# The mask of foreign edges in the attention layer: one VectorE operation and a bf16 product with the identity, instead of two bf16 products

### What does this kernel compute?

```python
m = xl[src] + xr[dst] + edge_attr @ We
m = leaky_relu(m, 0.2)
logits = m @ att
mx = segment_max(logits, dst, num_segments=n)
ex = exp(logits - mx[dst])
den = segment_sum(ex, dst, num_segments=n)
alpha = ex / (den[dst] + 1e-16)
out = segment_sum(xl[src] * alpha[:, None], dst, num_segments=n) + bias_out
```

### What was edited?

`node_max` and the exponential are as before. The mask was built in PSUM by two products: a constant -2^100 over the whole tile (`far_b` by `ones_b`), then +2^100 where the one-hot is 1 (`own_b`, the identity times 2^100, by `hot_t`). Now VectorE computes `miss = (hot_t - 1) * 2^100` into one of two bf16 buffers in `bend`, one step ahead of the product, and TensorE adds it with one product by the identity. The first product of `spreads` now stands behind the wait for `scores`.

```diff
+        miss = [m.bitcast(BF16)[:, 0:GE] for m in (spare[:, 3 * GE:3 * GE + GE // 2], k.staging[:, U * XW:U * XW + GE // 2])]
...
                 def bend(g, a):
                     wait(dve, now, in1, g, a)
                     wait(dve, now, spread, g, a, 2)
+                    wait(dve, now, onehotT_ready, g, a)
+                    nc.vector.tensor_scalar(miss[a % 2], hot_t[:, a % H, :], -1.0, BIG, ALU.add, ALU.mult)
                     nc.vector.scalar_tensor_tensor(leaky[:, a % 2, :], far_t[:, :], 0.2, far_t[:, :], ALU.mult, ALU.max)\
                         .then_inc(scores, 1)
...
                 def spreads(g, a):
                     b = a % 2
-                    nc.tensor.matmul(spread_ps[b], k.far_b[:, :], k.ones_b[:, 0:1].to_broadcast([P, GE]), start=True, stop=False)
-                    nc.tensor.matmul(spread_ps[b], k.own_b[:, :], hot_t[:, a % H, :], start=False, stop=False)
                     wait(pe, now, scores, g, a)
+                    nc.tensor.matmul(spread_ps[b], k.ident_b[:, :], miss[b], start=True, stop=False)
                     nc.tensor.matmul(spread_ps[b], att[:, :], leaky[:, b, :], start=False, stop=True).then_inc(spread, 1)
```

### Where does the old version spend its time?

One profiled execution on the slowest core, in us unless ns is written; L12 is line 12 of the kernel. 1 busy time (PEld: TensorE's weight loads), 2 busy tenths in 40 slices (PEclk: granted clock), 3 DMA queues, 4 the chain that ended last, 5 costly groups with the idle time before them and its releaser, 6 DMA issues. The chain is left out here.

```text
span 9288.4 us, 265209 instructions
## 1 busy us (share of the span) xinstructions
PE 7658.5 (82%) x54164; PEld 5553.0 (60%) x54387; DVE 6625.1 (71%) x23480; ACT 4566.3 (49%) x10047; POOL 6225.5 (67%) x6542
## 2 busy tenths in 40 slices
PE   3699999996777777777978999999995777777777
PEld 1344455554665656656965666666663666666666
DVE  6577777776666667777976777777777666666666
ACT  4266666664111111111334555666665666666666
POOL 4777777772777777774216777777763776667764
PEclk7555555557667677788989999999998999999999
DMA  6355555553433344446842222222221222222222
GB/s 190 102 142 146 146 149 152 150 150 92 112 109 112 112 114 115 115 119 183 263 131 55 56 55 55 54 54 53 52 46 37 54 51 51 51 51 51 51 51 48
DMA packets 1004337, 900.25 MB, mean 97 GB/s; under 512 B 689474, under 2 KB 748099, under 8 KB 1003590
## 3 DMA queue, kind: packets, MB, share of 16 engines
q0 software_dynamic: 243504, 526.87, 21.2%
q10 hardware_dynamic: 309878, 260.94, 10.0%
q1 hardware_dynamic: 450592, 109.24, 5.5%
HBM read 663.45 MB, written 248.90 MB: 98 GB/s over the span
## 5 line engine op out<-in xcount | busy, mean ns | idle before, releaser
L2007 POOL DMA_INDIRECT a_far<-attention_table,a_rows x1568 | 1536.9, 980 | 666.5 <-issue 491.5
L1765 POOL DMA_INDIRECT message_records<-hs,f_pos x1564 | 1516.6, 970 | 631.8 <-issue 422.9
L2263 POOL DMA_INDIRECT r_far<-node_table,r_rows x1568 | 1486.7, 948 | 631.1 <-issue 458.7
L1376 POOL DMA_INDIRECT near<-split_table,t_rows x1568 | 1514.6, 966 | 481.3 <-issue 477.2
L1849 ACT ACTIVATE f_hot_t<-banks 128x512 bf16<-128x512 bf16 x444 | 265.3, 598 | 1727.8 <-PE banks L1878 1679.9
L1889 PE MATMUL banks<-near,f_hot_t 128*128 x5292 | 540.1, 263 | 449.2 <-DVE hs L1818 443.4
L1564 PE MATMUL banks<-near,w_f 20*128 20x512 f32 x784 | 807.8, 1131 | 27.2 <-DVE list_store L1452 26.0
L1555 PE MATMUL banks<-near,t_hot 128*128 x5292 | 693.3, 304 | 164.4 <-SPq L1351 100.9
L1555 PEld LDWEIGHTS banks<-near,t_hot 128*128 128x128 bf16 x5292 | 586.0, 135 | 307.1 <-issue 223.2
L1889 PEld LDWEIGHTS banks<-near,f_hot_t 128*128 128x128 bf16 x5292 | 429.6, 117 | 548.2 <-issue 527.0
L2114 ACT ACTIVATE list_store<-banks,staging 128x512 f32<-128x512 f32 x442 | 304.0, 688 | 821.6 <-DVE staging L2071 817.0
(11 more groups left out here) (453 smaller groups left out, 19442.0 us busy)
## 6 DMA issues: line engine op xcount, KB each, us to landing
list_store<-soft_groups ACTq DMA_DIRECT2D x447, 256.0 KB
soft_groups<-near ACTq DMA_DIRECT2D x392, 256.0 KB
m_rows<-message_records SPq DMA_DIRECT2D x223, 264.0 KB
m_rows<-message_records POOLq DMA_DIRECT2D x223, 264.0 KB
near<-split_table,t_rows POOLq DMA_INDIRECT x1568
a_far<-attention_table,a_rows POOLq DMA_INDIRECT x1568
r_far<-node_table,r_rows POOLq DMA_INDIRECT x1568
message_records<-hs,f_pos POOLq DMA_INDIRECT x1564
```

The source lines that it names most:

```text
L1376: pool.indirect_dma_start(far[:, u * KG + q, :], None, k.table3[:, :], bass.IndirectOffsetOnAxis(ap=rows[:, u, q, C_SRC:C_SRC + 1].bitcast ...
L1765: pool.indirect_dma_start(k.mrec[:, :], bass.IndirectOffsetOnAxis(ap=pos[:, u, q:q + 1], axis=0), msg[:, u * KG + q, :], None)\
L2007: pool.indirect_dma_start(far[:, u, q, :], None, k.gtable[:, :], bass.IndirectOffsetOnAxis(ap=rows[:, a % R, q, C_SRC:C_SRC + 1].bitcast(I ...
L2263: pool.indirect_dma_start(far[:, u, q, 0:D], None, k.table[:, :], bass.IndirectOffsetOnAxis(ap=rows[:, a % R, q, M_DST - M_SRC:M_DST - M_S ...
```

### What were the times without the change?

| | before |
|---|---|
| median of three runs | 9290.66 us |
| profiled execution, its own time | 9289.99 us |
| its span | 9288.4 us |
| TensorE matmul busy | 7658.5 us, 82% |
| VectorE busy | 6625.1 us, 71% |
| ScalarE busy | 4566.3 us, 49% |
| GpSimd busy | 6225.5 us, 67% |
| gather of far rows in this layer, L2007 | 1568 DMAs, 1536.9 us busy, 980 ns each |

### What was predicted before the run?

The prediction took VectorE to replace TensorE as the attention loop's limit: about 0.07 us for some 90 early steps and 0.23 us for the other 350, 6 + 80 = 86 us, giving 9377 us, range 9320 to 9410 us.

### Faster or slower?

Run time went up by 1.1%.

The changed kernel takes 9392.68 us (9388.21 to 9396.02, six runs) against 9289.74 us (9287.27 to 9292.18, six runs) for the kernel before: a ratio of 1.0111, 95% interval 1.0098 to 1.0124, 103 us slower. In the profiled executions the spans are 9395.6 and 9288.4 us, 107.2 us apart.

What follows compares the result with a forecast made beforehand.

Steps and rivals of the forecast that it cites:

- the forecast 86 us: Attention loop: total predicted loss, 6 us from some 90 early steps plus 80 us from the other 350.
- VectorE takes over as the limit: Attention loop: VectorE's longer lap replaces TensorE as the limit, and a step grows by 0.19 to 0.26 us.
- VectorE's lap becomes 4.81 to 4.88 us: Attention loop: VectorE's lap of 4.52 us, read as its own work, plus 0.29 to 0.36 us for the new operation.
- Would leave TensorE 4.41 us: Attention loop: taking one mask product, 0.21 us, off TensorE's step of 4.62 us.
- VectorE's idle 0.54 us ahead of its copy of the far rows is probably issue: Attention step: this idle time counts as VectorE's own lap, not as a wait for TensorE.
- The other side: Attention loop: idle 0.54 us absorbs the operation; 350 steps shorten by up to 0.21 us, to 9220 us; chance of faster 0.07.
- Early in the loop little is lost: Early attention loop, GpSimd gathering without a pause, step 4.78 us: the longer lap costs about 0.07 us for some 90 steps.

### Why was the prediction right in its time and wrong in its parts?

The prediction named 9377 us, 9320 to 9410, and slower. The kernel takes 9392.68 us against 9289.74 us. The direction and the 103 us fit the forecast 86 us; the parts don't.

- **The main cause of the measured outcome was not in the prediction.** 68 of the 107 us between the two profiled spans arise in the relation loop of the next layer. The change adds 12 VectorE instructions ahead of it, and with that a jump back to the start of its loop has 8 instead of 20 instructions to run before VectorE stands still for the next packet of code: it goes on 5.5 us after the jump in both kernels, but 12 instructions further back, and a turn takes 39.83 instead of 38.58 us. With 12 one-column memsets put ahead of that loop in the kernel before, and nothing else, it took 9349.92 us against 9281.68 us; with 116 put there in the changed kernel, so that with the change's 12 the code lies 128 instructions further on, it took 9318.48 us, and that loop was back at 2123 us. The Trainium skill says in "Runtime: NRT & Kernel Launch", section "Instruction fetch mechanics", that a taken branch whose target isn't in the current window of two pages forces a DMA fetch of the target page before execution can continue. The traces agree: about 3 us of standstill behind the branch and some five fetched packets a turn, and neither when the changed kernel's code was moved by 16 instructions (9161.52 us). The section puts the refill at blocks of 16 KiB; the packets here have 8 kB, and the second gap opens at a position that repeats after 128 instructions, so for this kernel the measured 8 kB count.
- **"VectorE takes over as the limit"** of a step of the attention loop was right. With VectorE's operation added alone, both products kept, the attention loop took 2112.3 us, as with the whole change (2112.2 us), against 2073.2 us.
- **"VectorE's lap becomes 4.81 to 4.88 us"** is the step that failed: it is 4.65 us. Two terms were mis-sized. The operation was put at 0.29 to 0.36 us; it lasts 0.29 us, but the next starts 0.21 us after it. And the lap before was read as 4.52 us; without its wait for ScalarE it was 4.45 us, because the operation behind the copy of the far rows started 0.41 us after it in the step that I read, 0.51 us at the median, and starts 0.34 us after it when nothing is waited for. An ordinary step, which was 4.62 us long, grew by about 0.03 us, not by 0.19 to 0.26 us.
- **The loss that the attention loop did have**, 39 us against 86 us forecast, comes mostly from where the prediction didn't look: the steps around the branch at the end of each turn of eight, 4.96, 4.85 and 4.88 us against 4.69, 4.54 and 4.69 us. VectorE had slack in which it made up for the branch; now it has none.
- **"Would leave TensorE 4.41 us"** was wrong, though it didn't enter the sum. TensorE busy 96% of the time looked like the limit. With one product in place of two the kernel took 9280.84 us against 9281.68 us, and with no mask product at all 9273.49 us against 9276.14 us: an ordinary step stays at about 4.62 us, because TensorE's sums behind the mask wait for ScalarE's copy of the probabilities: their weights are loaded 0.32 us after its end in all three kernels, however many mask products ran before. That the way through ScalarE's copies sets the whole step is read from the timelines and not tried by a run.
- **"VectorE's idle 0.54 us ahead of its copy of the far rows is probably issue"** held. The interval into that copy is 0.78 us in both kernels, with VectorE the limit and without. The other side, that this stretch is a wait which absorbs the operation, fell; but a wait that did absorb most of it, 0.17 us of 0.21 us, stood one interval further on, behind the copy, and the prediction counted it as VectorE's own work.
- **"Early in the loop little is lost"** held: 4.87 us became 4.92 us a step over the first 40 steps, where GpSimd's gathers set the pace, 0.05 us more.

So it was luck that the total came close: two errors of opposite sign, 47 us too much in the attention loop and 68 us unseen in the next one.

### What carries over to other kernels?

After any change to an unrolled loop compare the loops behind it too, by first and last start of one operation; if one that wasn't touched has changed, look for idle "issue" behind its branch and for instruction fetches in the DMA queues, and move its code by a few cheap instructions before judging the change. An engine that is 96% busy isn't shown to be the limit: take the work away once, and see whether the step follows. And the price of an added operation is the distance to the next start, not its duration, set against a lap freed of its waits.

### What did the runs show of the hardware that I had not expected?

The place of the same code was worth more than the change itself: with the same relation loop, moved by a few instructions, it took 2195, 2127 or 1966 us. TensorE's granted clock goes with it: 0.91 where TensorE waits about 5 us at each turn for VectorE's row maximum (198.6 us in 40 waits between 7400 and 9000 us in the changed kernel), 0.93 where it waits 3.8 us (157.7 us in 42, the kernel before), and 1.00 where the longest such wait is 0.7 us. The values between are means of the two levels: in these 1600 us the clock is at 1.2 GHz for 263 us in the changed kernel and for 225 us in the kernel before, once in each turn, from 2 to 5 us after that wait began, and at 2.4 GHz for the rest.
